# Routed rows added to the nodes by accumulating DMAs, by choice and with positive gates, in place of loads, POOL differences and DVE sums

## What was changed

`yrows` is now laid out by choice: rows 0 to 8191 hold the first choice of each node, rows 8192 to 16383 the second. DVE takes the absolute value of the signed gate and a second small operation makes the offset by choice. The loads of pairs, POOL's subtractions and DVE's sums are gone. After the last scatter POOL issues two accumulating DMAs for each chunk of 512 nodes, straight from `yrows` into `res`, once the shared tile of that chunk has been added; the second choice follows four chunks behind and waits for the first. SP stores a chunk when both have landed.

```diff
-        yl = spare.rearrange("p (s k c d) -> p s k c d", s=NYL, k=TB, c=2)
+        gate = sb("gate", [P, NM, TB], F32)
+        second = sb("second", [P, NM, TB], F32)
...
@@ SP
-                if k == TAIL + 3:
-                    for r in range(NYS):
-                        sp.wait_ge(s_ysc[r], 16 * TB * len(range(r, TALL, NYS)))
-                    for c in range(NYL):
-                        load_y(c)
...
-                sp.wait_ge(s_sum, c + 1)
-                sp.wait_ge(*freed("yR", SPOS[c]))
+                sp.wait_ge(s_add[c], 32)
                 sp.dma_start(out[b].rearrange("(p t) d -> p t d", t=NT)[:, h * TB:(h + 1) * TB, :],
                              res[:, c * TB:(c + 1) * TB, :]).then_inc(s_out, 16)
             for c in range(SHARED):
-                if c + NYL < SHARED:
-                    load_y(c + NYL)
                 store_out(c)
@@ POOL
-            pool.iota(node_i[:, :, :, :], [[2 * N, NB], [2 * T, 2], [2, TB]], base=0, channel_multiplier=2 * TB).then_inc(s_iota, 1)
+            pool.iota(node_i[:, :, :, :], [[N, NB], [T, 2], [1, TB]], base=0, channel_multiplier=TB).then_inc(s_iota, 1)
...
-            for c in range(SHARED):
-                pool.wait_ge(s_yl[c % NYL], 16 * (c // NYL + 1))
-                v = yl[:, c % NYL, :, :, :]
-                pool.tensor_tensor(v[:, :, 0, :], v[:, :, 0, :], v[:, :, 1, :], ALU.subtract).then_inc(s_pair, 1)
+            for r in range(NYS):
+                pool.wait_ge(s_ysc[r], 16 * TB * len(range(r, TALL, NYS)))
+
+            def add_choice(c, which):
+                pool.wait_ge(*freed("yR", SPOS[c]))
+                if which:
+                    pool.wait_ge(s_add[c], 16)
+                r0 = which * NB * N + c * T
+                pool.dma_start(res[:, c * TB:(c + 1) * TB, :], yrows[r0:r0 + T, :].rearrange("(p k) d -> p k d", k=TB),
+                               accum_op=ALU.add).then_inc(s_add[c], 16)
+
+            LAG = 4
+            for i in range(SHARED + LAG):
+                if i < SHARED:
+                    add_choice(i, 0)
+                if i >= LAG:
+                    add_choice(i - LAG, 1)
@@ DVE
-                dve.scalar_tensor_tensor(yslot[:, i % NM, :], vsel[:, i % NM, :], 0.0, meta[:, :, D + 1], ALU.is_le, ALU.add).then_inc(s_yslot, 1)
+                dve.scalar_tensor_tensor(gate[:, i % NM, :], vsel[:, i % NM, :], -1.0, vsel[:, i % NM, :], ALU.mult, ALU.max)
+                dve.tensor_scalar(second[:, i % NM, :], vsel[:, i % NM, :], 0.0, float(NB * N), ALU.is_le, ALU.mult).then_inc(s_second, 1)
+                dve.wait_ge(s_second, i + 1)
+                dve.tensor_tensor(yslot[:, i % NM, :], second[:, i % NM, :], meta[:, :, D + 1], ALU.add).then_inc(s_yslot, 1)
...
-            def add_rows(c):
-                dve.wait_ge(s_pair, c + 1)
-                nodes = res[:, c * TB:(c + 1) * TB, :]
-                dve.tensor_tensor(nodes, yl[:, c % NYL, :, 0, :], nodes, ALU.add).then_inc(s_sum, 1)
```

More of the change, by code:

```diff
@@ L252, in gnn_moe_layer @@
         s_xh, s_xlc, s_hp, s_hf, s_hh, s_hh1, s_hl = (sem(n) for n in ("s_xh", "s_xlc", "s_hp", "s_hf", "s_hh", "s_hh1", "s_hl"))
-        s_dn, s_yTs, s_vsel, s_yslot, s_ysc = sem("s_dn"), sem("s_yTs"), sem("s_vsel"), sem("s_yslot"), sems("s_ysc", NYS)
-        s_yl, s_pair, s_sum, s_out = sems("s_yl", NYL), sem("s_pair"), sem("s_sum"), sem("s_out")
+        s_dn, s_yTs, s_vsel, s_second, s_yslot, s_ysc = sem("s_dn"), sem("s_yTs"), sem("s_vsel"), sem("s_second"), sem("s_yslot"), sems("s_ysc", NYS)
+        s_add, s_out = sems("s_add", SHARED), sem("s_out")
         block = ctx.enter_context(nc.Block())
@@ L394, in tails @@
                     sp.dma_start(xrows[bass.ds(r, T), :].rearrange("(p k) d -> p k d", k=TB), zrow[:, :, :]).then_inc(s_tail, 16)
[L396 to L399, removed]
             load_tile(0)
@@ L1237, in h_split, with rows_out @@
                 dve.tensor_tensor(hl[:, c, :], hf[:, g % 3, :], hh[:, c, :].bitcast(F32), ALU.subtract).then_inc(s_hl, 1)
-            def rows_out(k, done):
+            def rows_out(k):
                 i = order[k][1]
@@ L1245, in rows_out @@
                         dve.wait_ge(s_ysc[i % NYS], 16 * TB * (i // NYS))
-                    gate = vsel[:, i % NM, :].rearrange("p (k a) -> p k a", a=1).broadcast_to([P, TB, D])
-                    dve.tensor_tensor(ys[:, i % NYS, :, :], y, gate, ALU.mult).then_inc(emptied("yR", k), 1)
+                    g = gate[:, i % NM, :].rearrange("p (k a) -> p k a", a=1).broadcast_to([P, TB, D])
+                    dve.tensor_tensor(ys[:, i % NYS, :, :], y, g, ALU.mult).then_inc(emptied("yR", k), 1)
                 else:
                     nodes = res[:, i * TB:(i + 1) * TB, :]
-                    if i < done:
-                        dve.wait_ge(s_sum, i + 1)
                     dve.tensor_tensor(nodes, y, nodes, ALU.add).then_inc(emptied("yR", k), 1)
-            def add_rows(c):
-                dve.wait_ge(s_pair, c + 1)
-                nodes = res[:, c * TB:(c + 1) * TB, :]
-                dve.tensor_tensor(nodes, yl[:, c % NYL, :, 0, :], nodes, ALU.add).then_inc(s_sum, 1)
             def last_batch(k, c):
@@ L1280, in _ @@
             x_low(0)
-            done = 0
             for k in range(K + 2):
@@ L1290, in _ @@
                     if c == 2 and k >= 2:
-                        rows_out(k - 2, done)
+                        rows_out(k - 2)
                     if k <= 5:
                         last_batch(k, c)
[L1294 to L1302, removed]
 _INS = ["x", "adj", "L0_gnn_W", "L0_gnn_a", "L0_ffn_Wr", "L0_ffn_W1s", "L0_ffn_b1s", "L0_ffn_W2s", "L0_ffn_b2s",
```

## The program it belongs to

```python
# x: [8, 1024, 128] f32, 8192 nodes; E = 8 experts, K = 2 choices, F = 512
x = x + gnn(layernorm(x), adj, W, a)          # attention over adj, per batch
h = layernorm(x)
shared = gelu(h @ W1s + b1s) @ W2s + b2s
rw = softmax(h @ Wr); topw, topi = top_k(rw, 2); topw = topw / sum(topw)
mask = sum(one_hot(topi, E) * topw[..., None], axis=-2)
priv = gelu(h @ W1p[e] + b1p[e]) @ W2p[e] + b2p[e]   # for each expert e
x = x + shared + sum_e priv[e] * mask[e]
```

## The kernel as it stood

| what | value |
|---|---|
| median of 3 runs | 753.52 us (747.12 to 754.6) |
| the profiled execution, its own time / its span | 756.6 us / 754.8 us |
| PE / DVE / ACT / POOL busy, share of the span | 80% / 64% / 61% / 51% |
| scatters to `yrows` (L568), POOL | 156, 975 to 1497 ns each, 379.2 to 693.7 us |
| loads of pairs (L399) | 16 of 512 KB, issued 696.0 to 739.4 us, median 4.9 us to landing |
| stores of the output (L439) | 16, issued 716.3 to 752.3 us, median 4.3 us to landing |
| DVE sums (L1257) from 700 us on | 16, 886 ns each; the last begins at 751.68 us |
| `hh` cast on DVE (L1235), 500 to 680 us / from 700 us on | 445 ns / 900 ns each |

### Its profile

One profiled execution on the slowest core, in us unless ns is written; L12 is line 12 of the kernel. 1 busy time (PEld: TensorE's weight loads), 2 busy tenths in 40 slices (PEclk: granted clock), 3 DMA queues, 4 the chain that ended last, 5 costly groups with the idle time before them and its releaser, 6 DMA issues.

```text
span 754.8 us, 12228 instructions
## 1 busy us (share of the span) xinstructions
PE 606.5 (80%) x3772; PEld 510.5 (68%) x3772; DVE 485.0 (64%) x1178; ACT 458.2 (61%) x780; POOL 387.6 (51%) x400
## 2 busy tenths in 40 slices
PE   3762772969697796948777999999999999999775
PEld 3662672969687696936566777777777777777554
DVE  3351664565647566874685666776777677667887
ACT  3633655656565763544565777786777778777452
POOL 5014442756574755766167533435556555655632
PEclk9886795989898998988999999999999999999887
DMA  7744986837283654342366555547667676741676
GB/s 172 206 102 161 261 171 249 192 101 156 78 207 68 169 105 122 97 166 93 112 213 195 186 179 173 171 155 246 210 222 240 208 224 217 234 154 46 251 224 220
DMA packets 51482, 131.29 MB, mean 174 GB/s; under 512 B 11896, under 2 KB 16682, under 8 KB 49370
## 3 DMA queue, kind: packets, MB, share of 16 engines
q1 hardware_dynamic: 40026, 96.67, 39.9%
q0 software_dynamic: 11392, 33.85, 17.9%
HBM read 110.94 MB, written 38.15 MB: 198 GB/s over the span
## 4 chain that ended last, share of the span: by engine, by line
PE 33%; DVE 19%; DMA 17%; ACT 13%; issue 9%; SPq 4%; POOL 4%; DVEq 0%; ACTq 0%; POOLq 0%
PE bank L643 7%; PE bank L707 5%; PE bank L709 5%; PE bank L708 5%; DMA wst<-wsplit 4%; DVE hl L1237 4%; PE bank L758 4%; PE bank L610 4%; DMA crows<-csb 3%; ACT xn L804 3%; ACT hf L952 3%; DMA crow<-crows 3%; DVE hh L1235 2%; ACT hh L786 2%; DVE adjm L1247 2%
## 5 line engine op out<-in xcount | busy, mean ns | idle before, releaser
L568 POOL DMA_INDIRECT yrows<-adjm,yslot x156 | 158.8, 1018 | 148.4 <-DVE adjm L1247 98.7
L1237 DVE TENSOR_TENSOR hl<-hf,hh 128x512 fp32r<-128x512 f32 x220 | 155.9, 708 | 103.3 <-ACT hh L786 99.5
L643 PE MATMUL bank<-WhA,PT 128*128 128x129 f32 x1024 | 137.9, 291 | 24.4 <-DVE PT L1040 17.3
L952 ACT ACTIVATE hf<-bank,wst 128x512 f32<-128x512 f32 x156 | 107.4, 689 | 77.2 <-PE bank L709 71.5
L525 POOL DMA_INDIRECT xrows<-xn,sslot x128 | 124.9, 976 | 52.5 <-issue 42.2
L1040 DVE SCALAR_TENSOR_TENSOR PT<-R,Bc,bank 128x1024 f32<-128x1024 f32 x64 | 81.6, 1278 | 107.8 <-ACT R L876 82.2
L643 PEld LDWEIGHTS bank<-WhA,PT 128*128 128x128 f32 x1024 | 129.2, 205 | 26.5 <-DVE PT L1040 19.4
L876 ACT ACTIVATE R<-crow,nBc,Dc 128x1024 f32<-128x1024 f32 x64 | 78.2, 1230 | 98.5 <-DVE PT L1040 50.7
L952 ACT ACTIVATE hf<-bank,bw 128x512 f32<-128x512 f32 x64 | 43.8, 685 | 52.9 <-PE bank L709 52.8
L786 ACT ACTIVATE hh<-hf 128x512 fp32r<-128x512 f32 x110 | 69.5, 632 | 3.5
L707 PE MATMUL bank<-hh,wst 128*128 128x512 f32 x156 | 68.0, 436 | 0.0
(11 more groups left out here) (176 smaller groups left out, 1123.7 us busy)
## 6 DMA issues: line engine op xcount, KB each, us to landing
wst<-wsplit SPq DMA_DIRECT2D x78, 514.0 KB, 4.2
adjm<-in_adj_dram POOLq DMA_DIRECT2D x16, 1024.0 KB, 11.8
xs<-xrows SPq DMA_DIRECT2D x39, 264.0 KB, 4.7
wsplit<-wst SPq DMA_DIRECT2D x8, 1024.0 KB, 5.1
adjm<-yrows SPq DMA_DIRECT2D x16, 512.0 KB, 4.9
res<-in_x_dram SPq DMA_DIRECT2D x8, 512.0 KB, 5.8
crow<-crows SPq DMA_DIRECT2D x8, 512.0 KB, 4.6
xcols<-x2T SPq DMA_DIRECT2D x8, 512.0 KB, 5.8
```

The lines of the kernel that those rows point to most:

```text
L568: pool.indirect_dma_start(yrows, bass.IndirectOffsetOnAxis(ap=yslot[:, i % NM, t:t + 1], axis=0), ys[:, i % NYS, t, :], None, bounds_check ...
L643: i = pe.matmul(at[t // 3][:, t % 3, :], PT[:, n % 2, t * P:(t + 1) * P], WhA[:, b % 2, jt, :], start=(jt == 0 and t % 3 == 0), stop=(jt = ...
L952: act.activation(hf[:, g % 3, :], hps[g % NC][:, :], ACT.Gelu, bias=bias(k, 0, c)).then_inc(s_hf, 1)
L1237: dve.tensor_tensor(hl[:, c, :], hf[:, g % 3, :], hh[:, c, :].bitcast(F32), ALU.subtract).then_inc(s_hl, 1)
```

## Measured

Change in run time: +2.3%.

| | before | after |
|---|---|---|
| median | 752.43 us (4 runs, 747.12 to 754.6) | 769.44 us (4 runs, 767.29 to 770.65) |
| ratio | | 1.0234, 95% interval 1.0174 to 1.0294 |
| profiled execution, time / span | 756.6 / 754.8 us | 768.93 / 767.0 us |
| last scatter to `yrows` begins (last start of that line) | 693.7 us | 703.0 us |
| from there to the end of the span | 61.1 us | 64.0 us |

The kernel became 2.3% slower. The traces place most of the loss ahead of the stage that the change was aimed at: the last scatter comes 9.3 us later.

What follows compares the result with a forecast made beforehand. PE was taken to set the pace until about 690 us; in the tail, last shared tile 735 + two adds of 5 + store 4 = 749 us, about 749 from the median of 753.5; estimate 750, range 741 to 769.

Steps and rivals of the forecast that it cites:

- PE sets the pace, so the extra DVE operations cost nothing: Routed stage, until about 690 us: PE 96% busy, DVE near 70%, so two extra small DVE operations per tile cost nothing.
- The stall behind the loads of pairs would go, and PE would recover its pace in the tail: Tail: a shared tile's load of 10.18 us no longer starves PE; 137 instructions take 30 us, PE ends near 730.
- 735 was predicted: Tail: the last shared tile be added near 735 us, after PE ends near 730.
- Issue of 32 DMAs would take POOL 31 us and mostly fit under the shared tiles: Tail, POOL: 32 accumulating DMAs at 0.98 us each, a scatter's issue cost, take 31 us, mostly under the shared tiles.
- About 5 us each by the median landing of the old loads: End of the tail: first and second add behind the last shared tile take about 5 us each.
- as reckoned: End of the tail: the store after the last chunk's two adds takes 3 to 4 us.
- the other side: Tail: accumulating DMAs cost the engines double, 63 us from 697, end near 765 us; slower by over 1%: chance 0.36.
- an end at 749: End of the kernel: 735 + 5 + 5 + 4 = 749 us, against a span of 754.8.
- 63 us from 697: Tail, other side: some 38 us of engine time, 25 of it loads; doubled, 63 us, an end near 765.
- A range up to 769: Whole kernel: estimate 750 us, range 741 to 769.

## Review

### Why the prediction missed

The main cause of the measured 769.4 us against 752.4 is the two small DVE operations that were added to each routed tile, placed inside a loop that set the pace (13 us when added alone); the second is the price of accumulation on the DMA engines (7 us net when the DMAs were changed alone).

**"PE sets the pace, so the extra DVE operations cost nothing": this is the step that failed.** The prediction took 96% of PE and near 70% of DVE for proof that PE bounds the routed stage. A busy PE and a bounding PE were not the same. In most routed tiles PE's transposes wait until DVE has emptied the bank of the tile before (by PE's weight loads 35 times, for 39 routed tiles, in the trace of before); DVE in turn waits for ACT and ACT for PE; and the small operations stood on DVE between ACT's release and the freeing of that bank. The two added ones lengthen that stretch from 2.61 to 2.94 us and the tile from 6.90 to 7.21 us; over 39 routed tiles that is 12 us, and from the first scatter to the last the traces show 11.5 us between the change with and without them. Put alone into the kernel before, they took it to 763.0 us against 749.7, 13 us more. Moved, all four, to where DVE stood idle for 1.9 us, with everything else of the change kept, they gave 749.9 us, a ratio of 1.000 to the kernel before, although DVE did the same work as in the change. The row that told it was not among those that the sum rested on: in the trace of before PE's transposes idled 9.9 us for DVE in the routed stage, 28 times, 3.2 us of it in one wait at its start. That trace also held the size: where DVE had no small operations to do for a coming routed tile, in the last three steps of the routed tiles, DVE's writes of gated rows start 6.55 to 6.56 us apart (from 668.62 to 688.29 us), and with two such operations 6.89 to 6.90. The tiles coming there are shared ones, so this alone would not have proved it. In this kernel a PE 96% busy was still waiting for DVE in most tiles, and its busy share did not show that.

**The stall behind the loads of pairs would go, and PE would recover its pace in the tail: right.** Between 700 and 735 us PE runs at a granted clock of 1.00, where it had 0.83 and 0.89 with gaps (1.00 is the level of 2.4 GHz). Its transposes wait 2.1 us for DVE after 700 us where they waited 9.2, and the last shared tile is added from 741.5 us on. Less the 9.3 us by which the last scatter came late, that is 732, where 735 was predicted. DVE's cast takes 440 ns there, where its mean was 900. That mean was of two kinds: in the trace of before four of the nine casts after 700 us took 1.49 to 1.51 us, each while POOL was subtracting, and the other five 0.41 to 0.42, four of them while it was not. The Trainium skill, page "SBUF — State Buffer", section "Who interferes with whom", says that DVE and GpSimd share a port pair that is an exclusive lock; the trace of before agrees, with 1.5 us for a cast that met a subtraction and 0.42 for one that did not.

**Issue of 32 DMAs would take POOL 31 us and mostly fit under the shared tiles: right, POOL was busy 28.2 us with it.**

**"About 5 us each by the median landing of the old loads": the second miss, in size.** An accumulating DMA of 256 KB took 12.0 us to land as a median, not 5 (the old loads, plain ones of 512 KB issued by SP, took 4.9). From the last shared tile's add at 742 to the end were 25 us, not 14: the last chunk's first add took 12.2 us, its second 8.0 (755.25 to the store's issue at 763.3), and the store 3.7, as reckoned. With the same DMAs made plain, into spare SBUF, the landing is 4.8 us and the kernel takes 755.5 us, 12 less than the change by the ratios. The DMA share in the tail was 1.10 accumulating and 0.79 plain. The prediction had named that mechanism, an accumulate that costs the engines double, as the other side, with an end near 765 us; by the share of POOL's queue the 32 DMAs cost about 1.9 times as much accumulating as plain (46.7 against 24.9 us of engine time). The Trainium skill, page "DMA: Bandwidth & Descriptors", section "Rules for kernel authors", says that an accumulating DMA reads its destination and writes it later; the engine time agrees with such an extra pass, though no run here shows the reads by themselves, and the DMAs also went out in more packets (4608 against 2560).

**The sum.** The accumulating DMAs alone, with DVE's work as before, took 757.0 us, 7 more than before; the small operations alone 13 more. Together 20 by the medians and 22.5 by the ratios, where the whole change lost 17.6 by its ratio; each of these ratios is known to about 0.6%, and this difference was not resolved. Two sums of the prediction do not come out as written: an end at 749 is 5.8 us less than the span of 754.8, which taken from the median of 753.5 gives 748 and not 749, and on the other side 63 us from 697 is 760 and not 765. A range up to 769 held the price of the DMAs, but nothing for the routed stage, and so the time fell just outside. That it fell so near is luck: the way to a slower kernel that the prediction named was worth 7 us, and the other 13 were in no part of the forecast.

The version with the small operations moved is no faster than the kernel before (749.9 against 749.7 us) although it shortens a tile to about 6.56 us, below the 6.90 of before: what it gains in the routed stage it gives back in the tail. That the same move in the kernel before, without the accumulating DMAs, would be faster is likely but not shown; it was not tried.

### What to carry to other kernels

Before calling small operations free on an engine that is 70% busy, follow one period of the steady state around: which wait of the busiest engine ends last, on whom, and what stands on that engine between its own release and the instruction that is waited for. Here the new work stood there, and 0.33 us of it cost 0.31 us in every routed tile; put ahead of the engine's idle stretch it cost nothing that showed. An accumulating DMA in place of a load and two vector sums takes work from POOL and DVE and puts it on the DMA engines; count the share that they already have in that stretch (0.65 to 0.75 here) and nearly double that of the bytes moved so.

### What the runs showed of the hardware that was not expected

- Accumulating DRAM rows into SBUF cost the DMA engines 46.7 us of 16 engines for 8.4 MB, against 24.9 us for the same DMAs without the sum, and 4608 packets against 2560; one DMA of 256 KB took 0.84 us or more of POOL to issue, against 0.54 plain.
- Scatters of 512-byte rows to two halves of a tensor instead of neighbouring pairs made no difference that shows: median landing 3.3 us after, 3.4 before (400 to 700 us), and with the two small operations a tile took 7.21 us with the halves and 7.22 with the pairs.
- Two DVE operations on 128x4 elements cost the stream 0.27 us together, from start to start, where one operation on 128x512 costs 0.61.
